# All tokens through sorted expert tiles, and a longer three-pass second product, in an attention and mixture-of-experts kernel

## The edit

- Layer 2 has no dense pass. The tokens of batch 0 are sorted into 11 tiles, those of batches 1 to 3 into 19, each group with its own table, its own sorted buffer and without gaps between the experts (the buffers are cleared beforehand by one transfer each). Tokens are read and stored by pairs of tiles; the expert's second bias comes with its first weights.
- The logits of that routing are no longer made from the normalised x of layer 2. The output projection of layer 1 gets 16 more columns (`own_w`, `V0`), so that the matmuls that make its output give the logits as well, up to a factor per token, which `pick` and `lts` apply.
- In layer 4 the second products of blocks 13 to 47 (35 of 52) are made in three passes over split operands (`hi`, `lo`); the other 17 are made in float32 with the hidden rows as the stationary operand, four matmuls of 128 tokens each, straight into tokens by channels, so that their sum needs no transpose. The sum of the three-pass blocks is still copied and transposed (`yo`, `yt`).
- The product with the routing weights is on VectorE for blocks 13 to 51 (`gate`), on GpSimd for 1 to 12 (`gm`). The routing weights are cut into three bfloat16 pieces and spread by bfloat16 matmuls.
- `act`, `hm` and the split buffers have 8 places instead of 4. PSUM banks are handed out by a table (`BANKS`), each user waiting for the one before it.
- The normalisation of batch 0 in layers 1, 3 and 4 moves from ScalarE to VectorE. The order table of every engine is new. TensorE's has `fill` entries: two matmuls of ones by ones over 512 columns, whose result nobody reads.

```diff
-T0PAD = 24
-NP0 = (T0 + 1) // 2
+GROUPS = ((0,), (1, 2, 3))
+TILES = tuple(TPB * len(g) + E0 - 1 for g in GROUPS)
...
+T0 = sum(TILES)
...
+
+NORM_DVE = frozenset(((0, 0), (2, 0), (3, 0)))
+GATE_DVE = frozenset((13, 14, 15, 16, 17, 18, 19, 20, 21, 22, 23, 24, 25, 26, 27, 28, 29, 30, 31, 32, 33, 34, 35, 36, 37, 38, 39, 40, 41, 42, 43, 44, 45, 46, 47, 48, 49, 50, 51))
+SPLIT = frozenset((13, 14, 15, 16, 17, 18, 19, 20, 21, 22, 23, 24, 25, 26, 27, 28, 29, 30, 31, 32, 33, 34, 35, 36, 37, 38, 39, 40, 41, 42, 43, 44, 45, 46, 47))
+GX_PSUM = frozenset((1, 2, 3))
...
+        "warm:64 kv:0 kv:1 turn:0 value:0 fold:0 score:0 wT:0 kv:2 turn:1 route:0 score:1 wr:0 wturn:0 own:0 vr:0 own:1 "
+        "mix:0 mix:1 turn:2 wturn:1 score:2 turn:3 rank:0 own:2 own:3 score:3 regs:0 wturn:2 mix:2 mix:3 wturn:3 own:4 own:5 "
+        "own:6 mix:4 mix:5 mix:6 own:7 mix:7 regs:1 fill:10 kv:3 fill:34 xt:0 fill:5 rank:1 th:0 th:1 xt:1 xt:2 xt:3 ty:0 "
+        "v1:0 v1:1 regs:2 th:2 th:3 th:4 th:5 ty:1 th:6 th:7 ty:2 regs:3 xt:4 ty:3 th:8 regs:4 xt:5 fill:11 th:9 th:10 "
+        "regs:5 fill:16 fill:25 fill:32 fill:48 ty:4 ty:5 fill:30 fill:55 fill:17 fill:51 fill:53 fill:7 fill:4 v1:2 fill:21 "
+        "v1:3 fill:18 fill:26 fill:38 fill:19 xt:6 th:11 xt:7 th:12 th:13 xt:8 ty:6 th:14 ty:7 th:15 th:16 xt:9 turn3:0 ty:8 "
...
+            def clear(g):
+                sp.dma_start(xs_dram[g].rearrange("(n p) c -> p n c", p=P),
+                             zeros[:, :].unsqueeze(1).broadcast_to([P, TILES[g], C])).then_inc(s.padded[g], 16)
+
...
+                elif name == "hi":
+                    m = m_rows(n)
+                    hm_done(act_e, n)
+                    if n >= RING:
+                        act_e.wait_ge(s.snd_mm, n - RING + 1)
+                    nc.scalar.copy(high[0:m, n % RING, :], act[0:m, n % RING, :]).then_inc(s.hh_ready, 1)
...
                 elif name == "scatter":
-                    pool.wait_ge(s.slot_ready, n // TPB - FIRST + 1)
-                    nc.gpsimd.indirect_dma_start(xs_dram[:, :], bass.IndirectOffsetOnAxis(ap=slot0[:, own_rows(n)], axis=0),
-                                                 xn2[:, n, :], None).then_inc(s.scattered, 16)
+                    g = GROUP_OF[n // TPB]
+                    pool.wait_ge(s.slot_ready, g + 1)
+                    pool.wait_ge(s.padded[g], 16)
+                    xn_done(pool, 1, n // TPB, n % TPB)
+                    nc.gpsimd.indirect_dma_start(xs_dram[g][:, :], bass.IndirectOffsetOnAxis(ap=slot0[:, n:n + 1], axis=0),
+                                                 xn2[:, n, :], None).then_inc(s.scattered[g], 16)
...
                 elif name == "fetch":
-                    if n == FIRST * TPB:
-                        pool.wait_ge(s.home_ready, 1)
-                        for i in range(PAIRS0):
-                            pool.wait_ge(s.kept_y[i], 16 * len(range(i, NP0, PAIRS0)))
-                    nc.gpsimd.indirect_dma_start(xn2[:, n, :], None, ys_dram[:, :],
-                                                 bass.IndirectOffsetOnAxis(ap=home0[:, own_rows(n)], axis=0))\
-                        .then_inc(s.fetched[n // TPB], 16)
+                    g = GROUP_OF[n // TPB]
+                    kept_until(pool, PAIR0[g + 1])
+                    nc.gpsimd.indirect_dma_start(xn2[:, n, :], None, ys_dram[g][:, :],
+                                                 bass.IndirectOffsetOnAxis(ap=slot0[:, n:n + 1], axis=0))\
+                        .then_inc(s.fetched[n if n < TPB else TPB - 1 + n // TPB], 16)
...
+                elif name == "lo":
+                    m = m_rows(n)
+                    pool.wait_ge(s.hh_ready, n_split(n + 1))
+                    nc.gpsimd.tensor_tensor(low[0:m, n % RING, :], act[0:m, n % RING, :], high[0:m, n % RING, :].bitcast(F32),
+                                            ALU.subtract).then_inc(s.hl_ready, 1)
...
                 elif name == "pick":
-                    v.wait_ge(s.lg0_mm, c + 1)
-                    step(nc.vector.tensor_reduce(m0[:, c, :], logits0, AX, ALU.max))
-                    nc.vector.tensor_tensor(lt0[:, c, :, :], logits0, over(m0[:, c, :], E0), ALU.subtract)\
-                        .then_inc(s.lt0_ready, 1)
-                    step(nc.vector.tensor_tensor(oh0[:, c, :, :], logits0, over(m0[:, c, :], E0), ALU.is_equal))
+                    v.wait_ge(s.ln_rstd[0], c + 1)
+                    for h in range(2):
+                        n = 2 * c + h
+                        v.wait_ge(s.out0_mm, n + 1)
+                        last = nc.vector.tensor_tensor(lr0[:, c, 2 * h:2 * h + 2, :], own_part(n)[:, :, C:MIX],
+                                                       over(rstd[:, ln(0, c), 2 * h:2 * h + 2], E0), ALU.mult)
+                    step(last)
+                    for h in range(2):
+                        last = nc.vector.tensor_tensor(lr0[:, c, 2 * h:2 * h + 2, :], lr0[:, c, 2 * h:2 * h + 2, :],
+                                                       own_part(2 * c + h)[:, :, MIX:], ALU.add)
+                    step(last)
+                    step(nc.vector.tensor_reduce(m0[:, c, :], lr0[:, c, :, :], AX, ALU.max))
+                    step(nc.vector.tensor_tensor(oh0[:, c, :, :], lr0[:, c, :, :], over(m0[:, c, :], E0), ALU.is_equal))
                     step(nc.vector.tensor_tensor(oh0[:, c, :, :], oh0[:, c, :, :], rows_of(order8, TPB), ALU.mult))
-                    step(nc.vector.tensor_reduce(m0[:, c, :], oh0[:, c, :, :], AX, ALU.max))
-                    nc.vector.tensor_tensor(tiles(oh16, c), oh0[:, c, :, :], over(m0[:, c, :], E0), ALU.is_equal)\
+                    step(nc.vector.tensor_reduce(z0[:, c, :], oh0[:, c, :, :], AX, ALU.max))
+                    nc.vector.tensor_tensor(tiles(oh16, c), oh0[:, c, :, :], over(z0[:, c, :], E0), ALU.is_equal)\
                         .then_inc(s.oh_ready, 1)
...
+                elif name == "start":
+                    longest = TPB * len(GROUPS[c])
+                    total = bank[bank_of("tot", c)][:, 0:E0]
+                    past = over0[:, :, 0:longest]
+                    v.wait_ge(s.total_mm, c + 1)
+                    step(nc.vector.tensor_tensor(past, over(total, longest),
+                                                 tab_thr[:, 0:longest].unsqueeze(1).broadcast_to([P, E0, longest]), ALU.is_gt))
+                    nc.vector.tensor_reduce(count0[:, c, 1:], past, AX, ALU.add).then_inc(s.count_ready, 1)
+                    v.wait_ge(s.count_ready, c + 1)
+                    step(nc.vector.tensor_tensor_scan(upto0[:, c, :], ones[:, 0:1 + E0], count0[:, c, :], 0.0,
+                                                      ALU.mult, ALU.add))
+                    n = TPB * len(GROUPS[c])
+                    first = GROUPS[c][0]
+                    ranks = bank[bank_of("rank", c)][:, 0:n * E0].rearrange("p (t e) -> p t e", t=n)
+                    rk = rk0[:, first:first + len(GROUPS[c]), :, :].rearrange("p b j e -> p (b j) e")
+                    v.wait_ge(s.rank_mm, c + 1)
+                    step(nc.vector.scalar_tensor_tensor(rk, rows_of(upto0[:, c, 0:E0], n), float(P), ranks, ALU.mult, ALU.add))
+                    step(nc.vector.tensor_tensor(rk, rk, oh16[:, TPB * first:TPB * first + n, :], ALU.mult))
+                    step(nc.vector.tensor_reduce(zf[:, TPB * first:TPB * first + n], rk, AX, ALU.add))
+                    nc.vector.tensor_copy(slot0[:, TPB * first:TPB * first + n], zf[:, TPB * first:TPB * first + n])\
+                        .then_inc(s.slot_ready, 1)
                 elif name == "table":
-                    step(nc.vector.tensor_tensor(past0[:, :, :], tab_t.unsqueeze(2).broadcast_to([1, T0, E0]),
-                                                 upto0[:, :].unsqueeze(1).broadcast_to([1, T0, E0]), ALU.is_ge))
...
                 elif name == "comb":
-                    v.wait_ge(s.fetched[c], 16 * TPB)
+                    v.wait_ge(s.score_ready, c + 1)
+                    if c:
+                        v.wait_ge(s.fetched[TPB - 1 + c], 16 * TPB)
                     for t in range(c * TPB, (c + 1) * TPB):
-                        last = nc.vector.scalar_tensor_tensor(x[:, t, :], xn2[:, t, :], score0[:, t:t + 1], x[:, t, :], ALU.mult, ALU.add)
-                    last.then_inc(s.x2_ready, 1)
-                    v.wait_ge(s.x2_ready, c + 1)
+                        if c == 0:
+                            v.wait_ge(s.fetched[t], 16)
+                        nc.vector.scalar_tensor_tensor(x[:, t, :], xn2[:, t, :], score0[:, t:t + 1], x[:, t, :],
+                                                       ALU.mult, ALU.add).then_inc(s.x2_ready, 1)
+                    v.wait_ge(s.x2_ready, TPB * (c + 1))
                     statistics(2, c)
...
                 elif name == "gate":
                     v.wait_ge(s.up_ready, c + 1)
-                    v.wait_ge(s.e1_mm, c // N1 + 1)
-                    if split(c - 4):
```

(235 more changed lines are left out.)

1066 lines of the change are left out of this document (486 added, 580 removed), and 121 rows, old and new, of tables (BANK7, BANKS, ORDER).

## The computation

```python
x = x + _L0_xattn_ref(_layernorm(x), ctx, ...)   # one head, 32 keys per batch
x = x + _L0_ffn_ref(_layernorm(x), ...)          # 8 experts, each token goes to one
x = x + _L1_xattn_ref(_layernorm(x), ctx, ctx, mask, ...)  # 16 heads
x = x + _L1_ffn_ref(_layernorm(x), ...)          # 16 experts and a shared one

# _L0_ffn_ref: logits = (x @ w_red) @ wg_n.T; idx = argmax; scores = max of the softmax
h = gelu(x @ W1[idx] + b1[idx])                  # 128 -> 256, exact gelu
o = (h @ W2[idx] + b2[idx]) * scores             # 256 -> 128

# _L1_ffn_ref: combine holds 2.5 x the weights of the 4 chosen experts, 0 elsewhere
g = einsum('nh,eih->nei', x, w1); u = einsum('nh,eih->nei', x, w3)   # i = 96
y = einsum('nei,ehi->nh', silu(g) * u * combine[:, :, None], w2)
shared = (silu(x @ ws1.T) * (x @ ws3.T)) @ ws2.T
```

## Where the time went without the edit

| | before |
|---|---|
| median of 3 runs | 319.21 us |
| lowest, highest run | 311.5 us, 322.88 us |
| span of the profiled execution | 316.5 us |
| TensorE (PE) busy | 282.1 us (89%) |
| VectorE (DVE) busy | 180.7 us (57%) |
| ScalarE (ACT) busy | 179.6 us (57%) |
| GpSimd (POOL) busy | 163.8 us (52%) |

### One profiled run, no edit

The page is one execution under the profiler, slowest core; times in us unless marked ns, Lnnn a source line. Parts: engine busy times, 40 slices in busy tenths (PEclk is TensorE's granted clock), DMA queues, the critical chain, the costliest instruction groups (busy, mean ns, idle before and its releaser), DMA issues.

```text
span 316.5 us, 4762 instructions
## 1 busy us (share of the span) xinstructions
PE 282.1 (89%) x1474; PEld 199.2 (63%) x1474; DVE 180.7 (57%) x552; ACT 179.6 (57%) x331; POOL 163.8 (52%) x190
## 2 busy tenths in 40 slices
PE   8499999999988597868987898999898999889995
PEld 8488983443356486754554765576576588667873
DVE  3435365235033853364367777746859569995651
ACT  1636676666234773664436568864772478355661
POOL 2684566851303130307889775427663565551963
PEclk9855597999999999995797999999999999999998
DMA  6980000012613223211010000000000000000001
GB/s 211 406 341 5 1 3 0 33 35 67 168 50 108 69 67 102 59 52 42 8 41 8 2 0 2 2 0 2 1 2 0 33 1 2 0 34 0 2 0 66
DMA packets 13514, 16.04 MB, mean 51 GB/s; under 512 B 1858, under 2 KB 11186, under 8 KB 13106
## 3 DMA queue, kind: packets, MB, share of 16 engines
q1 hardware_dynamic: 9808, 12.34, 12.0%
q10 hardware_dynamic: 2914, 1.84, 1.9%
q0 software_dynamic: 768, 1.57, 1.6%
HBM read 11.68 MB, written 4.06 MB: 50 GB/s over the span
## 4 chain that ended last, share of the span: by engine, by line
PE 24%; DVE 17%; issue 6%; POOL 5%; ACT 5%; DVEq 0%; POOLq 0%; ACTq 0%
PE bank L1172 21%; POOL hm L882 2%; DVE act L1148 2%; POOL xn L864 2%; DVE hm L1157 1%; ACT at L743 1%; DVE x L1067 1%; POOL rstd L814 1%; DVE equal L1113 1%; PE bank L1448 1%; ACT act L779 1%; ACT L743 1%; DVE z L1084 1%; DVE rep L1127 1%; DVE x L917 1%
## 5 line engine op out<-in xcount | busy, mean ns | idle before, releaser
L1172 PE MATMUL bank<-xTh,gu1h 128*128 128x512 f32 (+1 forms) x104 | 50.3, 484 | 5.2 <-DVE hm L1148 2.6
L779 ACT ACTIVATE act<-bank 128x512 f32<-128x512 f32 (+1 forms) x52 | 30.9, 597 | 39.1 <-PE bank L1172 36.1
L1148 DVE TENSOR_TENSOR act<-act,bank 128x512 f32<-128x512 f32 x48 | 32.4, 684 | 33.0 <-ACT act L779 32.7
L889 POOL TENSOR_TENSOR lring<-hm,hring 128x512 fp32r<-128x512 f32 (+1 forms) x26 | 33.2, 1305 | 24.2 <-ACT hring L785 24.0
L1172 PE MATMUL bank<-xTl,gu1h 128*128 128x512 f32 (+1 forms) x104 | 42.4, 407 | 0.0
L1172 PE MATMUL bank<-xTh,gu1l 128*128 128x512 f32 (+1 forms) x104 | 42.1, 405 | 0.0
L882 POOL TENSOR_TENSOR hm<-act,gx 128x512 f32<-128x512 f32 x24 | 30.8, 1288 | 18.8 <-DVE act L1148 14.4
L631 ACT ACTIVATE xn<-x,shift_of,rstd 128x128 f32<-128x128 f32 x64 | 26.4, 483 | 17.6 <-POOL shift_of L816 17.6
L1172 PEld LDWEIGHTS bank<-xTh,gu1h 128*128 128x128 f32 (+1 forms) x104 | 20.2, 194 | 18.7 <-issue 5.9
L871 POOL TENSOR_TENSOR an<-at,rz 128x512 f32<-128x512 f32 x16 | 16.6, 1050 | 27.9 <-DVE rz L1089 27.0
L1172 PE MATMUL bank<-hm,w 128*128 128x512 f32 x48 | 26.0, 633 | 2.9 <-POOL hm L882 2.8
(11 more groups left out here) (214 smaller groups left out, 593.2 us busy)
## 6 DMA issues: line engine op xcount, KB each, us to landing
w<-in_w SPq DMA_DIRECT2D x19, 129.0 KB, 2.2
wf<-in_gu SPq DMA_DIRECT2D x1, 1632.0 KB, 15.4
xs<-sorted_x SPq DMA_DIRECT2D x19, 64.0 KB, 2.0
sorted_y<-ys ACTq DMA_DIRECT2D x9, 128.0 KB, 1.8
x<-in_x SPq DMA_DIRECT2D x4, 256.0 KB, 5.2
w_all<-in_w_all SPq DMA_DIRECT2D x1, 1024.0 KB, 8.6
w<-in_w SPq DMA_DIRECT2D x1, 1024.0 KB, 11.1
out_x<-x SPq DMA_DIRECT2D x4, 256.0 KB, 2.0
```

The source lines that it names most:

```text
L779: nc.scalar.activation(act[0:m, n % 4, :], bank[gate_bank(n)][0:m, :], ACT.Silu).then_inc(s.silu_ready, 1)
L889: nc.gpsimd.tensor_tensor(lring[0:m, n % 4, :], hm[0:m, n % 4, :], hring[0:m, n % 4, :].bitcast(F32), ALU.subtract).then_inc(s.lo_ready, 1)
L1148: nc.vector.tensor_tensor(dst[0:m, c % 4, :], act[0:m, c % 4, :], bank[up_bank(c)][0:m, :], ALU.mult).then_inc(s.up_ready, 1)
L1172: return nc.tensor.matmul(dst, lhsT, rhs, start=start, stop=stop, skip_group_check=True)
```

## A guess before measuring

The prediction took the kernel to be bound by a long ramp (batch 0's way to its first gate and up product), then by TensorE. 319 less 14 (batch 0), 9 (block phase and end) and 2 (warmer start) gave 294 us, between 280 and 309.

## On the chip

New time over old: 0.8624, so faster.

| | before | after |
|---|---|---|
| median of 4 runs each | 317.46 us | 270.36 us |
| lowest, highest run | 311.5 us, 322.88 us | 269.27 us, 271.64 us |
| time / time before, with 95% interval | | 0.8624 [0.8536, 0.8713] |
| span of the profiled execution | 316.5 us | 269.8 us |
| first gate and up product of the blocks | 137.18 us | 115.11 us |

By the medians the change made the kernel faster by 47.1 us; the ratio compares fast runs alone, of before those at 311.5 and 315.71 us, and by it the gain is about 43 us. In two later sittings 14 more runs of the kernel before took 307.9 to 322.8 us. The spans of the two profiled executions differ by 46.7 us, and the last two rows split them: 22.1 us were won before the first gate and up product and 24.6 us behind it.

A forecast was written before the change was run, and what follows sets the result against it.

The forecast's parts named there:

- 9 us in all, more a guess than a sum: Block phase and end of the kernel: deeper buffers and the copy and transpose leaving the way save 9 us together.
- nearly always busy, 179 us: From the first gate and up product at 137.2 us to the span's end at 316.5 us, TensorE hardly idles.
- deeper buffers take away some waits: Block phase: deeper buffers remove some waits; no size of its own, counted within the 9 us.
- nearly unchanged: Matmuls of the blocks, behind the first gate and up product: the change leaves them almost as they were.
- Layer 3 of batch 0 14 us earlier: Way of batch 0: a sort replaces the 42.5 us dense pass in layer 2, so layer 3 starts some 14 us earlier.
- run beside its attention as now: Remaining tiles run beside batch 0's attention as before, so the first gate and up product comes near 123 us.
- The warmer start, 2 us: Start of the kernel: a warmer start takes 2 us off the time.
- The copy at the end, 1.4 us: End of the kernel: copy at 312.0 us and transpose behind it, 1.4 us to the last addition, leave the way.
- The way to no gain: 30 tiles, batch 0's DRAM round trip and VectorE work delay the blocks; near 322 us; within 2% 0.08.

## Afterwards

### Why the prediction was right in direction and too small in size

It forecast 294 us by three terms: 14 us for batch 0, 9 us for the block phase and the tail, 2 us for a warmer start. The time was 270.4 us, below its range of 280 to 309 us. **The main cause of the outcome is that TensorE hardly waits any more in the block phase (the stretch from the first gate and up product to the end), because it may run further ahead of the hidden rows: 24.6 of the 46.7 us lie there, some 19 of them as idle time and lost clock, and limiting it to two blocks ahead, with all else kept, cost 25.3 us and made the phase as long as before (180.6 against 179.3 us). The other 22.1 us are the earlier arrival of batch 0 at the blocks: 11.2 us at its layer 2 and 10.9 us between that and the blocks.**

- **The term that failed: the block phase, "9 us in all, more a guess than a sum".** It rested on the reading that TensorE is "nearly always busy, 179 us" there. It was busy for 161.6 us of 179.3, and in 22 us of them the granted clock was 0.66 to 0.76. Idle time fell by 13.9 us (17.8 to 3.9), the missing clock by 5.1 us (6.8 to 1.7), and the spreading of the routing weights by 3.7 us (5.2 to 1.5), while fills added 0.8 us; that is about 21.9 of the 24.6 us. The rest isn't separated. The "deeper buffers take away some waits" was the right mechanism at about a third of its size. Moving one wait four gate and up pairs forward cost 5.2 us, so the order counts beside the room. That the kernel limited to two blocks ahead gives back just the whole gain is partly chance, since the order of the engines was laid out for more freedom; how bank table, eight places and order share the gain among them stays open.
- **The matmuls of the blocks "nearly unchanged": right in the main.** Giving one batch its old gates and second products back cost only 1.2 us; the spreading of the routing weights, 3.7 us less, was left out.
- **Layer 3 of batch 0 14 us earlier: right, partly by luck**, 13.4 us measured (98.10 to 84.69 us). The reason given was that the dense pass of 42.5 us leaves the way and a sort of about 40 us, begun with the slots at 44 us, comes in its place. The slots were there at 32.0 us, with the logits coming out of layer 1's output projection; but the first tile started only at 48.4 us, since TensorE came to it that late from its other work. So the slots came 12 us sooner than forecast, the way from them to layer 3 took 52.7 us instead of 40, and the two misses nearly cancelled. Up to the addition behind layer 2, 11.2 us were won. With the scatter of batch 0 held back by 13.6 us, to the time at which the kernel before knew its chosen experts, the addition came 6.1 us later and the kernel took 276.6 us, 6.3 us more: so about 6 us are the earlier routing, and about 5 us the sorted way, which is shorter than the dense pass. These two are good to some 3 us, because executions of the same instructions differ by up to 4 us on this way.
- **The remaining tiles "run beside its attention as now", so 123 us for the first gate and up product: 7.9 us too late**, measured 115.1 us. The stretch from the layer-3 transposes to it shrank from 39.1 to 30.4 us. With the normalisation of batch 0 back on ScalarE the kernel took 1.7 us more, and its way from layer 2 to the blocks 3.4 us more in the profile; the tiles, 2.0 instead of 2.5 us each beside it, fit to the rest, but no run separates it.
- **The warmer start, 2 us: wrong.** The granted clock up to the blocks was 0.89 before and 0.85 after. With all fills left out the kernel took 269.7 us, no more than with them.
- **The copy at the end, 1.4 us: right.** From the end of the last second product to the end of the span it took 4.6 us and takes 2.6 us.
- **The way to no gain**, 30 tiles at 2.5 us holding the blocks back, didn't come: a tile takes 2.0 us and the blocks start 22.1 us sooner.

The step could have been read from the page of before. The Trainium skill, page "Perfetto Trace Analysis", section "Identifying the Most-Contended Engine", says that matmul busy time is no measure of how close TensorE is to its limit and that the busy share of the weight loads is a better one. The traces agree: in the block phase TensorE's busy share was 90% already before, the weight loads' 63% (112.8 of 179.3 us), and after it 79% (122.4 of 154.7 us). The same page, section "Matmuls", says that independent groups should go round through different PSUM banks, so that one is emptied while the next is computed. No run here shows that by itself: the kernel limited to two blocks ahead kept all its banks, and its 25.3 us are the price of the added wait.

### What to carry to other kernels

Where TensorE is said to be busy nine tenths of a phase, count its idle time, the stretches at the lower clock and the start-to-start time of one repeated matmul before calling the phase matmul-bound; here the first two came to 17.8 and 6.8 us, of which 13.9 and 5.1 us were won, and the waits named which engine to run ahead of. In an engine that runs in order, how many pieces of independent work stand ahead of a wait is a parameter like a tile size: it needs buffers and banks together with the order, and is measured in one run by limiting it. When a long pass is replaced by one that also starts sooner, hold the start back once: here 13.6 us of delay cost only 6.3 us, because TensorE came to the first tile late in any case.

### What the runs showed of the hardware

- A wait of TensorE can cost more than its length. After the change, a wait that ended at 126.8 us after 1.68 us was followed by passes 0.43 us apart, where 0.23 us is the full rate; the granted clock was 0.50 from 128.1 to 131.5 us, the lower level of 1.2 GHz in place of 2.4 GHz. With that wait moved forward, and 7.24 us long, it was 0.50 from 121.3 to 128.1 us. But it is not certain: in two other kernels, one with the scatter of batch 0 held back and one with batch 1 as before, the same wait of 1.67 us was followed by passes 0.23 us apart.
- Executions of the same instructions can differ in where the clock rises. Between 40 and 50 us the granted clock was 0.52 after the change and 1.00 with one later wait moved; the first tile of batch 0 started at 48.4 and 44.1 us, the first gate and up product at 115.1 and 111.9 us.
- A higher clock gives nothing where TensorE isn't the last to come: without the fills the granted clock between 60 and 85 us was 0.86 instead of 1.00, and the kernel was no slower (269.7 against 270.4 us).
- By TensorE's starts after the change, a second product in three passes takes 0.72 us (35 in 25.1 us) and one in full float32 0.92 us (17 in 15.6 us).
